# Attention over an adjacency matrix on eight cores: two early reads of the edges, later node blocks, a late wait for the last store

## The chip, the cores and the metric

The kernel runs on the 8 cores of one Trainium2 chip, each with its own 1,024 rows of the result. The metric is the device time in microseconds (us) of the slowest core, as the median of several runs.

## The reference

There are 8,192 nodes with 256 features each (`x`), and an 8,192 x 8,192 matrix of edges, 0 or 1 as int32. One graph attention layer, a residual and a layer norm:

```python
H = x @ W_fc + b_fc
scores = (H @ w_att[:256])[:, None] + (H @ w_att[256:])[None, :] + b_att
alpha = softmax(where(adj > 0, scores, -1e9), axis=1)
y = x + alpha @ H
out = (y - mean(y)) / sqrt(var(y) + 1e-5)
```

The source part of a score is the same for a whole row and drops out of the softmax, so a row of the result is a sum over its edges of exp(destination score) times x, divided by the sum of those exponentials, projected by `W_fc` at the end.

## The kernel before

Each core holds the transposed edges of its rows in 32 chunks of 1 MB: 16 blocks `b` of 512 nodes, in two halves `h` of 512 rows. The chunks run in the order `CHUNKS`: (0,0), (0,1), (1,0) and so on to (13,1), and then (14,0), (15,0), (14,1), (15,1). A chunk `n` is loaded by SyncE into one of five buffers `raw`, turned into an fp16 mask in two parts by ScalarE (`to_mask`), and multiplied on TensorE (`products`): 4 tiles of nodes `t`, 4 tiles of rows `i`, and the weighted nodes `G` in a high and a low fp16 part, 32 matmuls. The sums of half 0 stand in PSUM banks 0 to 3, those of half 1 in banks 4 to 7.

`G` is made block by block: VectorE scores the nodes (`scores`), and a power on GpSimd makes the weights `e` relative to the largest score so far, which is brought up to date in eight segments of blocks (1, 1, 2, 3, 3, 2, 2 and 2 blocks). For a segment VectorE reduces its scores and writes them as a diagonal (`start_top`), TensorE spreads that to all partitions into the free side of a bank (`broadcast_top`), and VectorE reduces it (`finish_top`). Then the sums so far are rescaled (`rescale_low` on VectorE for half 0, `rescale_high` on ScalarE for half 1), and ScalarE and VectorE write `high(b)` and `low(b)`.

All engines work through a list by chunk number that is written out by hand. `SCORE_AT`, `LOAD_AT`, `SPREAD_AT` and `ADD_AT` say at which chunk a block is scored, loaded and added to the sum of all nodes, and a segment's top spread. SyncE goes through the chunks about five ahead of the masks, since a buffer must be free before its next load; the loads of nodes stand in the same queue as the edges, ahead of chunk `LOAD_AT`'s edges. The sum of all nodes is folded, broadcast by `total_nodes` and kept as `prior`, which the rows' sums start from.

At the end, for each of eight row tiles `r`: VectorE adds `prior` (`sums`, written to `Zf`) and takes a reciprocal, TensorE transposes (`transpose_sums`), ScalarE copies (`transposed`), TensorE projects (`project`), and VectorE adds the residual and takes mean and variance (`end_of`). GpSimd adds epsilon, takes the power -1/2 and, for six tiles, makes a shift (`inverse_deviation`, `mean_shift`). ScalarE normalises tiles 0 to 5, VectorE tiles 6 and 7, and SyncE stores in four pieces. Tiles 0 to 3 are finished between the matmuls of the last two chunks (`between_steps`), tiles 4 to 7 after and between the last chunk's tiles (`between_tiles`). A flag, made from limits on the data, decides whether each engine branches to a general path, which doesn't happen with these inputs; SyncE waits for the stores before its branch, and all engines meet in the barrier that closes the block.

Of the kernel before, what the change touches and what calls it, by code (L numbers as in the profile page):

```python
# [16 lines left out]
P = 128  # L17
# [33 lines left out]
SECOND_OPENED = {AT[(SEG_START[s], 1)]: s for s in range(1, SEGS)}  # L51
PARTS = 2
# [7 lines left out]
EPS = 1e-5  # L60
NEG_INF = -1.0e9
# [13 lines left out]
SCORE_AT = (None, 0, 2, 2, 4, 4, 5, 9, 10, 11, 16, 17, 19, 20, 24, 25)  # L75
LOAD_AT = SCORE_AT[:NB - 2] + (25, 26)

# [3 lines left out]
SPREAD_AT = (None, 1, 3, 6, 12, 18, 21, 26)  # L81
SPREAD_BANK = (0, 0, 1, 4, 5, 6, 3, 7)
SPREADS = {n: s for s, n in enumerate(SPREAD_AT) if s}

# [6 lines left out]
def build(nc, x_nodes, adjT, W_att, out):  # L91
    with ExitStack() as ctx:
# [43 lines left out]
        stats = sb("stats", [P, RT, 6])  # L136
        mv = sb("mv", [P, RT, 2])
        var = sb("var", [P, RT])
# [5 lines left out]
        step_bias = sb("step_bias", [P, 1])  # L144
        banks = ctx.enter_context(nc.psum_tensor("banks", [P, 8, 512], F32))
# [3 lines left out]
        consts_in = sem("consts_in")  # L149
# [14 lines left out]
        rescaled = [sem("rescaled0"), sem("rescaled1")]  # L164
        xsum_set, fold_set, prior_mm, prior_set = sem("xsum_set"), sem("fold_set"), sem("prior_mm"), sem("prior_set")
# [3 lines left out]
        class Finish:  # L169


            def __init__(self, path):
# [3 lines left out]
                self.var_set, self.rstd_set, self.shift_set = sem(path + "_var_set"), sem(path + "_rstd_set"), sem(path + "_shift_set")  # L176
# [72 lines left out]
        def reciprocal(dve, f, r):  # L249
            dve.wait_ge(f.zf_set, r + 1)  # L250
            nc.vector.reciprocal(rden[:, r:r + 1], Zf[:, r % IT, D:E1]).then_inc(f.rden_set, 1)

        def residual(dve, f, r):
            dve.wait_ge(f.y_mm, r + 1)
            dve.wait_ge(f.rden_set, r + 1)
            nc.vector.scalar_tensor_tensor(out=y[:, r, :], in0=y_bank(r), scalar=rden[:, r:r + 1],  # L256
                                           in1=xb[:, r, :], op0=ALU.mult, op1=ALU.add).then_inc(f.y_set, 1)

        def moments(dve, f, r):
            dve.wait_ge(f.y_set, r + 1)  # L260
            nc.vector.bn_stats(stats[:, r, :], y[:, r, :]).then_inc(f.stats_set, 1)
# [43 lines left out]
        block = ctx.enter_context(nc.Block())  # L305
# [10 lines left out]
        def _(sp):  # L316
            ahead = sp.mark_branch_hint_location()

# [6 lines left out]
            for n, (b, h) in enumerate(CHUNKS):  # L325
# [11 lines left out]
                else:  # L337
                    sp.dma_start(raw[:, n % RAW, :], adjT[b, h]).then_inc(raw_in[n % RAW], 16)
            store(sp, fast, 0, IT, stored)
# [5 lines left out]
            sp.wait_ge(stored, 16 * 4)  # L345
# [11 lines left out]
        def _(pool):  # L357
# [10 lines left out]
            nc.gpsimd.memset(prior[:, D:E1], N * TINY).then_inc(const_set, 1)  # L368
            for column, bound in ((G_MAX, SCORE_MAX), (G_MIN, SCORE_MAX), (G_SRC, SCORE_MAX),
# [35 lines left out]
        def _(act):  # L405
            ahead = act.mark_branch_hint_location()
# [34 lines left out]

            act.wait_ge(const_set, CONSTANTS)
            nc.scalar.activation(warm[:, :], step_bias[:, :], ACT.Exp)
# [14 lines left out]
            for r in range(IT):  # L458
# [28 lines left out]
        def _(dve):  # L487
# [125 lines left out]
            def sums(r):  # L613
                dve.wait_ge(tile_done, r + 1)
                if r >= IT:
                    dve.wait_ge(fast.zt_mm, r - IT + 1)
                    dve.wait_ge(fast.rden_set, r - IT + 1)
# [20 lines left out]
            for n, (b, h) in enumerate(CHUNKS):  # L638
                if n in SPREADS:
# [5 lines left out]
                if n + 1 in OPENED:  # L645
# [3 lines left out]
                    low(after)  # L649
                if 0 <= n - SOURCE_SLOT < RT:  # L650
# [18 lines left out]
            for r in range(IT):  # L669
                sums(r)  # L670
                reciprocal(dve, fast, r)
# [3 lines left out]
            for r in range(IT, RT - 1):  # L675
                sums(r)
                reciprocal(dve, fast, r)
# [15 lines left out]
            with general_path(dve, ahead, "general_dve", again):  # L693
# [13 lines left out]
                for h in range(HALVES):  # L707
                    if h:
                        dve.wait_ge(slow.zt_mm, IT)
                        dve.wait_ge(slow.rden_set, IT)  # L710
# [32 lines left out]
                    for r in range(h * IT, (h + 1) * IT):  # L743
                        step(nc.vector.tensor_copy(Zf[:, r % IT, 0:D], bank(r % IT)[:, 0:D]))
                        nc.vector.tensor_copy(Zf[:, r % IT, D:E1], bank(IT + r % IT)[:, 0:1]).then_inc(slow.zf_set, 1)
                        reciprocal(dve, slow, r)
# [6 lines left out]
        def _(pe):  # L753
# [36 lines left out]
            def products(n):  # L790
                b, h = CHUNKS[n]
                s = segment_of(b)
                opens, last_block = b == SEG_START[s], b == NB - 1
                if n == 1:
                    pe.wait_ge(wvec_set, 2)
                if n - 1 in SPREADS:
                    pe.wait_ge(top_set, SPREADS[n - 1] + 1)
                if n == AT[(NB - LAST_BLOCKS, HALVES - 1)]:
# [7 lines left out]
                for t, i in pairs:  # L806
                    if h == 0 and (i == 0 or last_block):
# [57 lines left out]
            for n in range(1, NCH):  # L865
                if n in SPREADS:
# [73 lines left out]
```

## Time and profile before

| | |
|---|---|
| median of 3 runs | 159.45 us (158.89 to 159.46) |
| profiled execution, its own time | 159.0 us |
| its span, slowest core (core 0) | 157.2 us |
| spans of the cores | 155.7 to 157.2 us |
| TensorE busy | 138.7 us, 88% |
| VectorE, ScalarE, GpSimd busy | 73%, 72%, 18% |
| mean rate of the DMA queues | 277 GB/s over the span |

The span runs from the first instruction to the last on the slowest core; 1.8 us of the execution lie outside it. A busy share is an average over stages with different limits, so the rows below are by stage.

### The profile page before, as it was taken

How to read it: one execution, taken by the hardware profiler on the slowest of the kernel's cores; microseconds unless marked ns; L12 is line 12 of the kernel's file. 1: busy time of each engine (PE TensorE's matmuls, PEld its weight loads, DVE VectorE, ACT ScalarE, POOL GpSimd, SP SyncE). 2: the span in 40 equal slices, each digit the busy share in tenths (PEclk: the TensorE clock that was granted, in tenths of full speed). 3: DMA queues.
4: the chain of work that ended last, by engine and by line, in shares of the span. 5: the costliest groups of instructions: out<-in, count | busy, mean ns of one | idle time of the engine just before them, and what ended most of it. 6: DMA issues, size and time to landing. Idle time of an engine off the chain costs nothing.

```text
span 157.2 us, 3289 instructions; the slowest of 8 cores (155.7 to 157.2 us)
## 1 busy us (share of the span) xinstructions
PE 138.7 (88%) x1183; PEld 117.8 (75%) x1183; DVE 114.3 (73%) x401; ACT 112.7 (72%) x175; POOL 28.4 (18%) x58
## 2 busy tenths in 40 slices
PE   6988838969999987999999978999999999999930
PEld 6877626848888865888887856888888888887810
DVE  0289495199739497989899999374998994457780
ACT  3135659299998955998949488899888999633430
POOL 3400300310070000080000310130004300055270
PEclk9999995999999999999999999999999999999995
DMA  4999999999999999999999999999999991000325
GB/s 112 218 323 304 357 342 311 360 360 336 309 337 347 345 353 342 338 323 345 303 317 306 310 330 342 365 325 330 347 342 346 331 352 77 4 0 0 136 65 77
DMA packets 7650, 43.49 MB, mean 277 GB/s; under 512 B 848, under 2 KB 1104, under 8 KB 3536
## 3 DMA queue, kind: packets, MB, share of 16 engines
q1 hardware_dynamic: 7632, 43.26, 83.4%
q8 instruction: 10, 0.16, 0.4%
q14 instruction: 8, 0.07, 0.2%
HBM read 42.21 MB, written 1.05 MB: 275 GB/s over the span
## 4 chain that ended last, share of the span: by engine, by line
DMA 43%; PE 37%; ACT 9%; DVE 4%; POOL 2%; issue 2%; SPq 0%; ACTq 0%
DMA raw<-in_adjT 39%; PE banks L776 32%; ACT mask L439 6%; DMA x_all<-in_x_nodes 4%; PE banks L246 3%; ACT G L420 2%; POOL rstd L276 1%; PE banks L231 1%; DVE junk_dve L501 1%; DVE mask L632 1%; ACT banks L430 1%; PE banks L762 1%; POOL var L274 1%; DVE Zf L618 1%; PE banks L769 0%
## 5 line engine op out<-in xcount | busy, mean ns | idle before, releaser
L776 PE MATMUL banks<-G,mask 128*128 128x257 f16 x1024 | 119.3, 275 | 9.6 <-ACT mask L439 8.6
L776 PEld LDWEIGHTS banks<-G,mask 128*128 128x128 f16 x1024 | 99.0, 98 | 27.8 <-issue 10.0
L439 ACT ACTIVATE mask<-raw,step_bias 128x1024 f16<-128x1024 int32 x62 | 67.4, 1140 | 15.0 <-DMA raw<-in_adjT 15.0
L387 POOL TENSOR_TENSOR e<-euler,above 128x4 f32<-128x4 f32 (+1 forms) x15 | 17.5, 1179 | 99.8 <-DVE above L526 99.8
L420 ACT ACTIVATE G<-x_all,e 128x256 f16<-128x256 f32 x64 | 27.1, 496 | 4.1 <-POOL e L387 4.0
L541 DVE SCALAR_TENSOR_TENSOR G<-x_all,e,G 128x256 f16<-128x256 f32 x64 | 26.7, 481 | 4.5 <-ACT G L420 4.4
L501 DVE CUSTOM_DVE_ANT_0 junk_dve<-x_all,wd 128x256 bf16<-128x256 f32 x60 | 21.6, 421 | 0.3 <-DMA x_all<-in_x_nodes 0.3
L549 DVE TENSOR_SCALAR banks<-banks,e 128x257 f32<-128x257 f32 x28 | 11.7, 485 | 9.5 <-PE banks L776 6.7
L568 DVE TENSOR_TENSOR xsum<-xsum,x_all 128x1024 f32<-128x1024 f32 x14 | 17.1, 1220 | 0.0
L430 ACT ACTIVATE banks<-banks,e 128x257 f32<-128x257 f32 x28 | 10.7, 439 | 1.8 <-PE banks L776 1.8
L246 PE MATMUL banks<-consts,ZT 128*128 128x256 f32 x32 | 8.2, 382 | 0.0
L518 DVE TENSOR_REDUCE top<-banks 128x1 f32<-128x128 f32 x8 | 2.3, 290 | 7.8 <-PE banks L762 7.8
L238 ACT ACTIVATE ZT<-banks 128x256 f32<-128x256 f32 x8 | 3.1, 382 | 6.4 <-PE banks L231 6.4
L256 DVE SCALAR_TENSOR_TENSOR y<-banks,rden,xb 128x256 f32<-128x256 f32 x8 | 3.9, 481 | 4.9 <-PE banks L246 4.9
L758 PE MATMUL banks<-warm 128*128 128x128 f16 x71 | 6.1, 255 | 1.1 <-DVE warm L620 1.1
L758 PEld LDWEIGHTS banks<-warm 128*128 128x128 f16 x71 | 5.5, 117 | 1.1 <-DVE warm L620 1.1
L289 ACT ACTIVATE y<-y,shift_out,rstd 128x256 f32<-128x256 f32 x6 | 3.6, 596 | 3.5 <-POOL shift_out L284 3.5
L246 PEld LDWEIGHTS banks<-consts,ZT 128*128 128x128 f32 x32 | 5.5, 190 | 0.6
L274 POOL TENSOR_SCALAR var<-mv 128x1 f32<-128x1 f32 x8 | 1.9, 231 | 20.5 <-DVE mv L265 20.3
L501 DVE DVE_READ_ACCUMULATOR2_ANT s_dst<- 128x1 f32 x64 | 5.3, 83 | 0.0
L618 DVE TENSOR_TENSOR Zf<-prior,banks 128x257 f32<-128x257 f32 x8 | 3.3, 417 | 2.4 <-PE banks L776 2.4
L276 POOL TENSOR_TENSOR rstd<-var,mhalf 128x1 f32<-128x1 f32 x8 | 4.6, 573 | 0.7
(72 smaller groups left out, 66.3 us busy)
## 6 DMA issues: line engine op xcount, KB each, us to landing
raw<-in_adjT SPq DMA_DIRECT2D x32, 1024.0 KB, 16.3
x_all<-in_x_nodes SPq DMA_DIRECT2D x16, 512.0 KB, 17.2
out<-y SPq DMA_DIRECT2D x1, 512.0 KB, 3.0
consts<-in_W_att SPq DMA_DIRECT2D x1, 259.5 KB, 3.1
out<-y SPq DMA_DIRECT2D x1, 256.0 KB, 4.0
out<-y SPq DMA_DIRECT2D x2, 128.0 KB, 3.3
```

What stands on the lines that cost most here:

```text
L246: last = nc.tensor.matmul(y_bank(r), ZT[:, r % 2, k * P:(k + 1) * P], Wsb[:, k, :], start=(k == 0), stop=(k == KD - 1))
L276: nc.gpsimd.tensor_tensor(rstd[:, r:r + 1], var[:, r:r + 1], mhalf[:, :], ALU.pow).then_inc(f.rstd_set, 1)
L387: nc.gpsimd.tensor_tensor(e[:, cols], euler[:, 0:JT + with_factor], above[:, cols], ALU.pow).then_inc(e_set, 1)
L420: nc.scalar.activation(g_slot(b)[:, t, 0, 0:D], x_all[:, b * JT + t, :], ACT.Copy, scale=e[:, at:at + 1])\
L430: nc.scalar.activation(bank(r)[:, 0:E1], bank(r)[:, 0:E1], ACT.Copy, scale=e[:, rescale(s)])\
L439: nc.scalar.activation(mask[:, n % MSK, at], raw[:, n % RAW, at], ACT.Sigmoid, bias=step_bias[:, 0:1], scale=200.0).then_inc(mask_set, 1)
L501: nc.vector.tensor_tensor_reduce(out=junk_dve[:, t % 2, :], in0=x_all[:, t, :], in1=vector, scale=1.0, scalar=0.0, op0=ALU.mult, op1=ALU.a ...
L541: nc.vector.scalar_tensor_tensor(out=g[:, t, 1, 0:D], in0=x_all[:, j, :], scalar=e[:, at:at + 1], in1=g[:, t, 0, 0:D], op0=ALU.mult, op1=A ...
L549: nc.vector.tensor_scalar(bank(r)[:, 0:E1], bank(r)[:, 0:E1], e[:, rescale(s)], None, ALU.mult)\
L568: nc.vector.tensor_tensor(xsum[:, :, :], first, x_all[:, q * JT:(q + 1) * JT, :], ALU.add).then_inc(xsum_set, 1)
L758: nc.tensor.matmul(bank(5)[:, 0:P], warm16[:, :], warm16[:, :], start=True, stop=True)
L776: return nc.tensor.matmul(bank(h * IT + i)[:, 0:E1], mask[:, n % MSK, at:at + P], g_slot(b)[:, t, part, 0:E1], start=(b == 0 and t == 0 an ...
```

## The change

- ScalarE issues two small reads of the first edge chunk (16 rows of 32 bytes each, at its first and its last rows) before anything else, and waits for both ahead of its first activation.
- `LOAD_AT` of blocks 12, 13, 14 and 15 goes from chunks 19, 20, 25, 26 to 21, 22, 26, 27. The scores of these blocks go from 19, 20, 24, 25 to 20, 21, 25, 26, the spread of segment 6 from chunk 21 to 22 (into bank 4, whose side VectorE clears after segment 3), and that of segment 7 from the start of chunk 26 to before its last quarter. Block 15 is added to the sum one chunk later, and fold and `total_nodes` come one chunk later.
- The rescale of half 1 for the last segment goes on ScalarE from behind mask 29 to behind mask 30, followed by the first `transposed`.
- In the second half of the rows, each transposition and projection comes one tile later on TensorE; VectorE takes the sums of all four tiles first and one reciprocal for four tiles, in either half.
- Epsilon enters the variance as a third group of statistics that stands there from the start, so GpSimd's addition goes.
- SyncE waits for the stores behind the barrier, and its branch hint stands after the loads.

```diff
-SOURCE_SLOT, BIAS_SLOT, FOLD_SLOT, TOTAL_SLOT, GUARD_SLOT = 6, 12, 26, 28, 29
-ADD_AT = (None,) + tuple(min(q + 8, 20) for q in range(1, 11)) + (20, 22, 23, 26, 26)
-CONSTANTS = 12
+SOURCE_SLOT, BIAS_SLOT, FOLD_SLOT, TOTAL_SLOT, GUARD_SLOT = 6, 12, 27, 29, 29
+ADD_AT = (None,) + tuple(min(q + 8, 20) for q in range(1, 11)) + (20, 22, 23, 26, 27)
+CONSTANTS = 14
+TOUCHES = 16
...
-SCORE_AT = (None, 0, 2, 2, 4, 4, 5, 9, 10, 11, 16, 17, 19, 20, 24, 25)
-LOAD_AT = SCORE_AT[:NB - 2] + (25, 26)
-SPREAD_AT = (None, 1, 3, 6, 12, 18, 21, 26)
-SPREAD_BANK = (0, 0, 1, 4, 5, 6, 3, 7)
+SCORE_AT = (None, 0, 2, 2, 4, 4, 5, 9, 10, 11, 16, 17, 20, 21, 25, 26)
+LOAD_AT = SCORE_AT[:NB - 4] + (21, 22, 26, 27)
+SPREAD_AT = (None, (1, 0), (3, 0), (6, 0), (12, 0), (18, 0), (22, 0), (26, 3))
+SPREAD_BANK = (0, 0, 1, 4, 5, 6, 4, 7)
+ZEROED = 3
...
-            nc.gpsimd.tensor_scalar(var[:, r:r + 1], mv[:, r, 1:2], EPS, None, ALU.add).then_inc(f.var_set, 1)
-            pool.wait_ge(f.var_set, r + 1)
-            nc.gpsimd.tensor_tensor(rstd[:, r:r + 1], var[:, r:r + 1], mhalf[:, :], ALU.pow).then_inc(f.rstd_set, 1)
+            nc.gpsimd.tensor_tensor(rstd[:, r:r + 1], mv[:, r, 1:2], mhalf[:, :], ALU.pow).then_inc(f.rstd_set, 1)
...
             again = sp.value_load(flag[0:1, 0:1], min_val=0, max_val=1)
-            sp.wait_ge(stored, 16 * 4)
...
         def _(act):
+            act.dma_start(touch[:, 0, :], adjT[0, 0, 0:TOUCHES, 0:8]).then_inc(touched, 16)
+            act.dma_start(touch[:, 1, :], adjT[0, 0, P - TOUCHES:P, 0:8]).then_inc(touched, 16)
...
             act.wait_ge(const_set, CONSTANTS)
+            act.wait_ge(touched, 16 * 2)
             nc.scalar.activation(warm[:, :], step_bias[:, :], ACT.Exp)
...
-                if n + 1 in SECOND_OPENED:
+                if n + 1 in SECOND_OPENED and n + 1 != LAST_OPENED:
                     rescale_high(SECOND_OPENED[n + 1])
+                if n == LAST_OPENED:
+                    rescale_high(SEGS - 1)
+                    transposed(act, fast, 0)
...
+                if s == ZEROED:
+                    nc.vector.memset(side(SPREAD_BANK[s]), 0.0).then_inc(side_zeroed, 1)
...
-            for r in range(IT, RT - 1):
+            for r in range(IT, RT):
                 sums(r)
-                reciprocal(dve, fast, r)
-            residual(dve, fast, IT)
-            sums(RT - 1)
-            reciprocal(dve, fast, RT - 1)
-            moments(dve, fast, IT)
-            deviation(dve, fast, IT)
-            end_of(dve, fast, IT + 1)
+            reciprocals(dve, fast, 1)
+            for r in range(IT, RT - 2):
+                end_of(dve, fast, r)
...
-                if i >= 1:
-                    transpose_sums(pe, fast, IT + i - 1)
                 if i >= 2:
-                    project(pe, fast, IT + i - 2)
+                    transpose_sums(pe, fast, IT + i - 2)
+                if i >= 3:
+                    project(pe, fast, IT + i - 3)
...
+        body.close()
+        nc.sync.wait_ge(stored, 16 * 4)
```

The new `reciprocals` takes four tiles at once:

```python
def reciprocals(dve, f, h):
    dve.wait_ge(f.zf_set, (h + 1) * IT)
    nc.vector.reciprocal(rden[:, h * IT:(h + 1) * IT], Zf[:, :, D]).then_inc(f.rden_set, 1)
```

## Rows read from the trace of the kernel before

**Rows 1.** Busy time by stretch, core 0: start:end, length, engines, clock, DMA share, GB/s.

```profile
12.00:100.00 88.00, 78.62 (x680) 66.20 (x681) 71.07 (x255) 68.78 (x105) 12.21 (x11) 0.98 1.00 334
100.00:135.00 35.00, 34.84 (x314) 30.22 (x312) 26.82 (x89) 33.35 (x50) 5.25 (x4) 1.00 0.87 298
```

**Rows 2.** Timeline, chunks 17 to 21: start, length, engine, line, idle before and releaser.

```profile
83.67 3.73 PE L776 MATMUL banks<-G,mask 128*128 128x257 f16 x32 [0.21 <-ACT mask L439]
...
92.31 3.72 PE L776 MATMUL banks<-G,mask 128*128 128x257 f16 x32 [1.12 <-ACT mask L439]
...
96.74 3.72 PE L776 MATMUL banks<-G,mask 128*128 128x257 f16 x32 [0.71 <-ACT mask L439]
...
99.60 2.19 ACT L439 ACTIVATE mask<-raw,step_bias 128x1024 f16<-128x1024 int32 x2 [0.64 <-DMA raw<-in_adjT]
```

**Rows 3.** Chain that ended last, chunks 22 to 25: start, length, what.

```profile
104.57 14.39 PE banks L776 x128
```

**Rows 4.** DMA issued between 84.6 and 84.8 us (edge chunk 22), last number to landing.

```profile
raw<-in_adjT SPq DMA_DIRECT2D x1, 1024.0 KB, 17.2
```

**Rows 5.** Timeline, the last segment's top, from block 15's scores to chunk 28.

```profile
114.71 0.42 DVE L501 CUSTOM_DVE_ANT_0 junk_dve<-x_all,wd 128x256 bf16<-128x256 f32 x1 [0.27 <-DMA x_all<-in_x_nodes]
...
116.47 0.29 DVE L514 TENSOR_SCALAR diag<-ident,top_part 128x128 f32<-128x128 f32 x1
...
118.80 0.38 PE L762 MATMUL banks<-diag,ones 128*128 128x128 f32 x2
...
119.99 3.11 POOL L387 TENSOR_TENSOR e<-euler,above 128x5 f32<-128x5 f32 x2 [16.35 <-DVE above L526]
...
123.34 1.66 DVE L549 TENSOR_SCALAR banks<-banks,e 128x257 f32<-128x257 f32 x4
...
125.19 1.67 DVE L541 SCALAR_TENSOR_TENSOR G<-x_all,e,G 128x256 f16<-128x256 f32 x4
...
126.72 8.17 PE L776 MATMUL banks<-G,mask 128*128 128x257 f16 x72
```

**Rows 6.** Costliest groups, the power on GpSimd: busy us, mean ns of one, idle before.

```profile
L387 POOL TENSOR_TENSOR e<-euler,above 128x4 f32<-128x4 f32 (+1 forms) x15 | 17.5, 1179 | 99.8 <-DVE above L526 99.8
```

**Rows 7.** Chain that ended last, from tile 4's sums to the end.

```profile
144.17 0.43 DVE Zf L618
...
147.19 0.43 DVE Zf L618
...
148.44 0.24 POOL var L274
...
152.27 0.59 POOL rstd L276
...
152.88 0.41 DVE y L294
```

**Rows 8.** Timeline, the last row tile's mean and variance on VectorE.

```profile
151.40 0.18 DVE L265 BATCH_NORM_AGGREGATE mv<-stats 128x2 f32<-128x6 f32 x1
```

**Rows 9.** Branch (L310) and closing barrier (L92): duration ns, first and last start.

```profile
L310 SPq COMPARE_BRANCH  x1: 59/59/59, 156.4 to 156.4; - x1
...
L92 PEldq EVENT_SEMAPHORE  x1: 51/51/51, 157.1 to 157.1; - x1
```

**Rows 10.** Busy time by stretch, core 0, the start of the loads.

```profile
4.00:5.50 1.50, 1.45 (x9) 1.42 (x10) 0.91 (x4) 0.71 (x2) 1.42 (x4) 1.00 0.72 66
...
12.00:20.00 8.00, 6.94 (x59) 5.68 (x60) 5.89 (x25) 5.17 (x9) 1.21 (x1) 1.00 1.00 338
```

**Rows 11.** Timeline, ScalarE's first table, the copies of the weights, and chunk 2.

```profile
0.80 1.28 ACT L443 ACT_TABLE_LOAD   x1 [0.80 <-PEq L931]
...
4.75 0.81 ACT L446 ACTIVATE WT<-banks 128x256 f32<-128x256 f32 x2 [2.45 <-PE banks L844]
...
23.99 5.04 PE L776 MATMUL banks<-G,mask 128*128 128x257 f16 x32 [2.99 <-ACT mask L439]
```

**Rows 12.** DMA issued between 1.75 and 1.9 us (edge chunk 0), last number to landing.

```profile
raw<-in_adjT SPq DMA_DIRECT2D x1, 1024.0 KB, 8.8
```

More of the change, by code:

```diff
@@ L70, in segment_of @@
     return max(s for s in range(SEGS) if SEG_START[s] <= b)
-SCORE_AT = (None, 0, 2, 2, 4, 4, 5, 9, 10, 11, 16, 17, 19, 20, 24, 25)
-LOAD_AT = SCORE_AT[:NB - 2] + (25, 26)
-SPREAD_AT = (None, 1, 3, 6, 12, 18, 21, 26)
-SPREAD_BANK = (0, 0, 1, 4, 5, 6, 3, 7)
-SPREADS = {n: s for s, n in enumerate(SPREAD_AT) if s}
+SCORE_AT = (None, 0, 2, 2, 4, 4, 5, 9, 10, 11, 16, 17, 20, 21, 25, 26)
[3 more added lines that the diff above has]
+ZEROED = 3
+SPREADS = {n: s for s, (n, t) in enumerate(SPREAD_AT[1:], 1)}
 TOTAL_PIECES = ((4, 0, SIDE - E1), (5, SIDE - E1, 2 * (SIDE - E1)), (6, 2 * (SIDE - E1), D))
@@ L147, in build @@
         batt = consts[:, BATT_COL:BATT_COL + 1]
-        consts_in = sem("consts_in")
+        consts_in, touched = sem("consts_in"), sem("touched")
         wt_mm, wt_set, wt_bias_set = sem("wt_mm"), sem("wt_set"), sem("wt_bias_set")
@@ L175, in __init__ @@
                 self.y_set, self.stats_set, self.mv_set = sem(path + "_y_set"), sem(path + "_stats_set"), sem(path + "_mv_set")
-                self.var_set, self.rstd_set, self.shift_set = sem(path + "_var_set"), sem(path + "_rstd_set"), sem(path + "_shift_set")
+                self.rstd_set, self.shift_set = sem(path + "_rstd_set"), sem(path + "_shift_set")
                 self.out_dve, self.out_act = sem(path + "_out_dve"), sem(path + "_out_act")
@@ L247, in project @@
             last.then_inc(f.y_mm, 1)
-        def reciprocal(dve, f, r):
-            dve.wait_ge(f.zf_set, r + 1)
-            nc.vector.reciprocal(rden[:, r:r + 1], Zf[:, r % IT, D:E1]).then_inc(f.rden_set, 1)
+        def reciprocals(dve, f, h):
+            dve.wait_ge(f.zf_set, (h + 1) * IT)
+            nc.vector.reciprocal(rden[:, h * IT:(h + 1) * IT], Zf[:, :, D]).then_inc(f.rden_set, 1)
         def residual(dve, f, r):
             dve.wait_ge(f.y_mm, r + 1)
-            dve.wait_ge(f.rden_set, r + 1)
+            dve.wait_ge(f.rden_set, r // IT + 1)
             nc.vector.scalar_tensor_tensor(out=y[:, r, :], in0=y_bank(r), scalar=rden[:, r:r + 1],
@@ L303, in store @@
             sp.dma_start(out[:, r0 * D:r1 * D], y[:, r0:r1, :].rearrange("p r d -> p (r d)")).then_inc(done, 16)
-        block = ctx.enter_context(nc.Block())
+        body = ExitStack()
+        block = body.enter_context(nc.Block())
         @contextmanager
@@ L338, in _ @@
                     sp.dma_start(raw[:, n % RAW, :], adjT[b, h]).then_inc(raw_in[n % RAW], 16)
+            ahead = sp.mark_branch_hint_location()
             store(sp, fast, 0, IT, stored)
@@ L453, in _ @@
                     to_mask(n)
-                if n + 1 in SECOND_OPENED:
+                if n + 1 in SECOND_OPENED and n + 1 != LAST_OPENED:
                     rescale_high(SECOND_OPENED[n + 1])
+                if n == LAST_OPENED:
+                    rescale_high(SEGS - 1)
+                    transposed(act, fast, 0)
                 if n + 1 in OPENED:
                     high(OPENED[n + 1])
-            for r in range(IT):
+            for r in range(1, IT):
                 transposed(act, fast, r)
@@ L638, in _ @@
             for n, (b, h) in enumerate(CHUNKS):
-                if n in SPREADS:
+                at_start = n in SPREADS and SPREAD_AT[SPREADS[n]][1] == 0
+                if at_start:
                     finish_top(SPREADS[n])
@@ L649, in _ @@
                     low(after)
+                if n in SPREADS and not at_start:
+                    finish_top(SPREADS[n])
                 if 0 <= n - SOURCE_SLOT < RT:
@@ L745, in _ @@
                         nc.vector.tensor_copy(Zf[:, r % IT, D:E1], bank(IT + r % IT)[:, 0:1]).then_inc(slow.zf_set, 1)
-                        reciprocal(dve, slow, r)
+                    reciprocals(dve, slow, h)
                     for r in range(h * IT, (h + 1) * IT):
@@ L793, in products @@
                 opens, last_block = b == SEG_START[s], b == NB - 1
+                if n in SPREADS and SPREAD_AT[SPREADS[n]][1] == 0:
+                    broadcast_top(SPREADS[n])
+                if n == TOTAL_SLOT:
+                    total_nodes()
                 if n == 1:
@@ L797, in products @@
                     pe.wait_ge(top_set, SPREADS[n - 1] + 1)
+                    if SPREADS[n - 1] == ZEROED:
+                        pe.wait_ge(side_zeroed, 1)
                 if n == AT[(NB - LAST_BLOCKS, HALVES - 1)]:
@@ L806, in products @@
                 for t, i in pairs:
+                    if t and i == 0 and n in SPREADS and SPREAD_AT[SPREADS[n]][1] == t:
+                        broadcast_top(SPREADS[n])
                     if h == 0 and (i == 0 or last_block):
```

28 lines of the change are left out of this document (15 added, 13 removed).

## The prediction

> **What bounds the kernel now.** I read the busy time by stretch first [rows 1]. From 12 to 100 us the 16 DMA engines are full (share 1.00, 334 GB/s), while TensorE is busy 78.62 of 88 us: about 9.4 us of gaps, so this stretch goes at the pace of the loads. From 100 to 135 us TensorE is busy 34.84 of 35 us and sets the pace itself. Behind that comes a chain of small steps [rows 7] and a store.
>
> Next, the order of time around the hand-over from loads to TensorE [rows 2]. A chunk is 32 matmuls. Chunk 17 starts at 83.67 and chunk 18 follows without a wait; chunk 19 waits 1.12 us, chunk 20 0.71 us, and chunk 21 starts 1.2 us after its mask does, at 99.60 + 1.2 = 100.8. Each of these waits is for a mask, and the mask at 99.60 for edges (0.64 us). From chunk 22 on, at 104.57, the chain of work runs in one piece over TensorE [rows 3]: 14.39 us for four chunks, which start 3.56 us apart. So a load that is late before chunk 22 costs the end; one late afterwards costs only if it uses up the lead of the masks.
>
> **Nodes later.** Blocks 12 and 13 of nodes leave the places ahead of edge chunks 19 and 20 for 21 and 22; blocks 14 and 15 go one chunk later, to 26 and 27. The queue of loads is one, so order is arrival. A block of nodes is 512 KB: at 338 GB/s [rows 10] 1.55 us, an edge chunk 3.1 us. Edges 19 come 1.55 us earlier, 20 by 3.1, 21 by 1.55, 22 as before. Then the waits of chunks 19 and 20 are gone: with 0.22 us for one broadcast, TensorE is ready for chunk 21 at 83.67 + 0.22 + 4 x 3.56 = 98.1. Edges 21 land near 98.05 and their mask lets it start 1.2 us later, 99.25. Chunk 22 is ready at 99.25 + 3.56 + 0.22 = 103.0; its edges, issued at 84.7, landed 17.2 us later at 101.9 [rows 4] and still do, so it starts at 103.1 instead of 104.57: 1.5 us won. Nobody on VectorE should miss the nodes: block 13 is scored in chunk 21's turn, by my estimate at 100 to 101.4 us, and what hangs on it is wanted at 103.1.
>
> What is late next is the last segment's top. Today block 15 lands at 114.7, its scores and the diagonal take until 116.47 + 0.29, 2.05 us, and the broadcast waits only for TensorE, 118.80 [rows 5]. Afterwards block 15 stands behind edge chunk 26, 3.1 us later: 117.8, diagonal ready at 119.9. Chunk 26 starts at 103.1 + 4 x 3.56 = 117.3, and the broadcast was put before its last quarter, after 24 of its 32 matmuls or 2.67 us: 120.0. That just meets. From the broadcast to the power on GpSimd are 1.2 us (118.80 to 119.99). A power has a mean of 1179 ns [rows 6], the first one here at most 1.93 (the pair's 3.11 less a mean one, with two additions of VectorE beside it). From the rescale on VectorE to the start of the low tiles it is 1.85 us (123.34 to 125.19), and the first of four that take 1.67 needs about 0.4 to 0.5 [rows 5]. Sum 4.6 to 5.5 us, against 0.22 + 0.89 + 3.56 = 4.67 that TensorE has to do. So chunk 28 waits 0 to 0.8 us; I take 0.4, the middle, since one addition instead of two stands beside it. That gives chunk 28 at 125.1 (126.72 before).
>
> The node total (0.58 us on TensorE) then goes ahead of chunk 29 instead of 28, and the fold of the sums lies between the low tiles of blocks 14 and 15 on VectorE. That brings chunk 29 to 129.45 against 126.72 + 3.56 = 130.28. ScalarE now has the power's result later, and the last rescale comes behind mask 30: by its own durations it releases chunk 30's first tiles a few tenths late. Of the 1.5 us I keep 0.5 at chunk 30; the bounds are 0 and 1.5. Hidden are the clearing of a side bank on VectorE, by the lead of TensorE's other work there (as long as one more short instruction on it makes no chunk wait), the two more constants on GpSimd, by the wait for the weights, and SyncE's node issues at their new places, since SyncE waits for masks anyway. The longer input of the variance step I cost at nothing: three more columns.
>
> **The tail.** Before, TensorE went from tile 4's sums at 144.17 to tile 7's at 147.19, 3.02 us, because it stopped for each tile's sums [rows 7]. Now each transposition comes one tile later: three tiles of 4 matmuls, each 4 x 14.39/128 = 0.45 [rows 3], two short transpositions and nothing to wait for, about 1.55 us. But the first projection then ends about where it did, so VectorE's four row groups, the last of which ends at 151.58 [rows 8], come only some 0.25 us earlier (my estimate: the sum and reciprocal that stood between the first group's steps now stand ahead of them). GpSimd's chain is what gains: four additions of 0.24 with 0.07 behind each leave it, 4 x 0.31 = 1.24 us of the 4.4 from 148.44 to 152.86 [rows 7]. Bound by VectorE instead, the last power starts 0.1 us after 151.33, ends at 152.0, and the last normalisation, which follows a check on VectorE, at 152.45 instead of 153.29. I take 0.85 us; 0.45 if the merged reciprocal, which now waits for all four sums, is on the path.
>
> **The end.** The last store is down when SyncE branches, at 156.4; the last engine leaves the barrier at 157.2 with the span [rows 9]. Some 0.75 us come after the store today. Behind the change the branch and barrier run while the store is under way, and they are over before it as long as it takes longer than they do. I take 0.75; 0 if what follows the program grows by as much.
>
> **The two touches.** From 4.0 to 5.5 us the loads move 66 GB/s, against 338 later [rows 10]. That is 1.5 x (1 - 66/338) = 1.2 us of loading lost, on the slowest core, and since the loads set the pace to chunk 22, an earlier start of all of them comes through. Whether the pause belongs to the edges' first read the trace can't say: three tensors are met for the first time there. Bounds: 0 and 1.2; I take a third, 0.4. Their own two issues on ScalarE cost nothing: it waits until 4.75 [rows 11] for the transposed weights. The new wait, though, stands ahead of its first activation, perhaps of the table too. Queued behind are the weights' copies, for which TensorE's attention vectors and then VectorE's first scores wait.
>
> The Trainium skill (DMA: Bandwidth & Descriptors, "Issuing engines are not separate DMA queues") says that DMAs of every issuing engine run on the same 16 DMA engines and interleave. By that rule a pause met by the touches would be met ahead of the weights instead, the term would be 0 and the sum 0.4 us higher. All loads of this trace go through SyncE's queue, so no row here shows two queues side by side.
>
> **Sum.** 0.5 + 0.85 + 0.75 + 0.4 = 2.5 us. The profiled execution took 159.0 (157.2 and 1.8 outside): 156.5. The median of the runs, 159.45, lies 0.45 above it: 156.95. I say 156.8. The runs before spread over 0.57 us, so about 0.5%, 0.8 us, is what can be told from no change.
>
> **Rivals.** *The touches change nothing*: loads start as now, 0.4 us more, 157.2. For it: the pause may belong to the nodes or the weights, which are not touched. Against it: the edges are most of what is loaded. *The whole pause goes*, 1.2 instead of 0.4: 156.0, or 155.5 if chunk 28 doesn't wait either. *The last top comes late*: the diagonal meets its broadcast with 0.1 us to spare. If block 15 lands 1.5 us later than I worked out, TensorE stands in chunk 26 for it, the front's 0.5 is gone, 0.9 more is lost, and the time is 158.2. Against it: the queue keeps its order, and block 15 only changes places with edge chunk 26 in it. *The touches hold ScalarE*, the one on the other side: if their 32-byte rows land only with the first edge chunk, 8.8 us after issue [rows 12], near 10.0 us, then a table load of 1.28 us and the first activation [rows 11] put the copies at about 11.5 instead of 4.75, 6.75 us late. TensorE has 2.99 us of wait at chunk 2 to take that from [rows 11]; 3.75 us are left: 156.8 + 0.4 + 3.75 = 161.0. It costs from a landing near 6.2 us on, and turns the result to slower near 9.3. Against it: nothing is queued ahead of them on ScalarE.
>
> **Chances.** Forecast 0.42 (its own range 156.2 to 157.1), touches without effect 0.27, the whole pause gone 0.10, late top 0.13, ScalarE held 0.05, and 0.03 that terms cancel to no change. Faster by over 0.5% (below 158.65) are the first three and 0.08 of the fourth: 0.87. Within 0.5% are the fourth's rest and two thirds of the last, 0.07; slower are ScalarE held and its third, 0.06. The range 155.5 to 158.2 leaves out the last two and the edges of the others.
>
> **What would show it.** Right: no wait of TensorE for a mask at chunks 19 and 20, a short one at 21 and at 28; the additions on GpSimd gone and VectorE's row groups back to back to the end; the span ending within 0.1 us of the last store's landing; more than 66 GB/s between 4 and 5.5 us. Wrong: TensorE idle inside chunk 26 behind the diagonal, the copies of the weights behind the touches, or a time outside the span of more than 1.8 us.

## The result, and the profile after

The changed kernel took 157.0 us, median of 6 runs (156.46 to 157.41), against 158.89 (158.04 to 159.46) for the kernel before beside it: ratio 0.9882, interval 0.9845 to 0.9919, 1.9 us less. In the runs told below it was 156.67 against 159.01: 0.9860 (0.9818 to 0.9902), 2.3 us less. The profiled execution took 156.82, with a span of 155.4 on core 6, the slowest, and so 1.4 us outside the span (1.8 before). Forecast were 156.8 and 2.5 us. The ratios leave out three runs of the experiments below, which took 2 to 7% longer while the cores of one die showed a lower clock.

The busy time by stretch, after, core 6, with the columns of [rows 1]:

```profile
12.00:100.00 88.00, 82.16 (x748) 70.24 (x746) 72.69 (x261) 72.84 (x112) 12.20 (x11) 1.00 1.00 332
100.00:135.00 35.00, 32.70 (x293) 28.18 (x291) 26.58 (x87) 29.25 (x44) 5.96 (x4) 1.00 0.87 299
```

Up to 100 us TensorE is busy for 3.5 us more, with the loads at nearly the same rate (332 GB/s, 334 before). But 2.75 of these aren't work won: the wait for the early reads holds TensorE back at the start, and so 44 of its warm-up matmuls, whose results nobody uses, fall behind 12 us, where there were none before:

```profile
12.00:100.00 88.00, 2.75 (x44) 2.50 (x43) 1.00 1.00 332
```

Of the chunks' own matmuls, 690 lie in this stretch, and 670 on core 0 before: nearly two thirds of a chunk, some 2.2 us at 3.56 us a chunk. Their busy time grows by only 0.56 us (77.90 to 78.46), as the mean clock was 0.98 before and is 1.00. From 100 to 135 TensorE is no longer full: 32.70 of 35 us, 34.84 before. What the first stretch won, the second gave back. The chain that ended last shows where:

```profile
101.75 1.16 ACT mask L448
...
103.04 17.06 PE banks L790 x152
120.10 0.24 PE banks L776 x2
120.36 0.30 DVE top L531
...
121.13 2.99 POOL e L394 x2
...
124.42 0.50 ACT G L429
124.92 1.04 ACT mask L448
...
126.21 3.72 PE banks L790 x32
129.93 0.56 PE banks L783 x6
```

Chunk 22 starts at 103.04 (104.57 in [rows 3]). But where one piece over TensorE used to run on, the chain now leaves it at the last broadcast, 120.10, goes over GpSimd's power and ScalarE's `high` tiles to a mask, and is back at chunk 28 at 126.21 (126.72 in [rows 5]). Then comes the node total, 0.56 us, which used to stand ahead of chunk 28.

To see this on every core, here are the starts of chunks as means of the eight cores, from the profiled execution of each kernel (us), then the time from chunk 30's start to the last store's issue, and from the last store's landing to the span's end:

| kernel | 22 | 26 | 28 | 30 | 30 to issue | landing to end |
|---|---|---|---|---|---|---|
| before | 103.70 | 118.18 | 125.89 | 133.01 | 19.56 | 0.77 |
| after | 102.29 | 116.65 | 125.70 | 133.41 | 18.63 | 0.03 |
| after, run again | 101.87 | 116.37 | 125.34 | 133.05 | 18.63 | 0.03 |

The front, as this text calls the chunks, wins 1.4 us at chunk 22 in the first pair and is 0.4 behind at chunk 30. Beside the change run again, three kernels with the old front on the same chip (`tail_alone`, `hint_alone`, `wait_alone`) have chunk 22 at 103.87 to 104.22 and chunk 30 at 133.27 to 133.57: there 2.0 to 2.4 us are won, and 0.2 to 0.5 are left. From chunk 26 to chunk 30 the change takes 16.7 to 16.8 us, where it took 14.8; 0.24 of that is the broadcast, which used to stand ahead of chunk 26. The tail keeps 0.93 us, 0.84 of them behind chunk 31's start (11.59 us to the issue instead of 12.43), and the end 0.74.

### The profile page after: what moved, and what is told of

It is laid out like the page before. It is cut to its first block, busy times and chain, and to the rows that moved or that the text cites. A ratio compares the mean times of both kernels' runs of the same rounds, so it can differ in the third digit from the quotient of the medians.

```text
span 155.4 us, 3282 instructions; the slowest of 8 cores (154.5 to 155.4 us)
## 1 busy us (share of the span) xinstructions
PE 138.7 (89%) x1183; PEld 118.5 (76%) x1183; DVE 113.6 (73%) x396; ACT 112.5 (72%) x175; POOL 27.2 (17%) x52
## 3 DMA queue, kind: packets, MB, share of 16 engines
HBM read 42.21 MB, written 1.05 MB: 278 GB/s over the span
## 4 chain that ended last, share of the span: by engine, by line
DMA 33%; PE 27%; ACT 12%; DVE 9%; POOL 4%; issue 3%; ACTq 0%; POOLq 0%
DMA raw<-in_adjT 33%; PE banks L790 20%; ACT mask L448 8%; PE banks L254 4%; POOL e L394 3%; ACT G L429 3%; DVE junk_dve L514 2%; DVE G L556 1%; PE banks L239 1%; DVE banks L564 1%; ACT banks L439 1%; PE banks L776 1%; DVE y L264 1%; DVE top L531 1%; DVE stats L269 1%
## 5 line engine op out<-in xcount | busy, mean ns | idle before, releaser
L790 PE MATMUL banks<-G,mask 128*128 128x257 f16 x1024 | 117.6, 273 | 7.6 <-ACT mask L448 6.7
L394 POOL TENSOR_TENSOR e<-euler,above 128x4 f32<-128x4 f32 (+1 forms) x15 | 18.2, 1225 | 99.7 <-DVE above L541 99.7
L429 ACT ACTIVATE G<-x_all,e 128x256 f16<-128x256 f32 x64 | 27.2, 498 | 6.0 <-POOL e L394 4.9
L282 POOL TENSOR_TENSOR rstd<-mv,mhalf 128x1 f32<-128x1 f32 x8 | 4.5, 558 | 21.3 <-DVE mv L273 21.3
L873 PE MATMUL banks<-WT,wcol 128*128 128x257 f32 x8 | 3.8, 651 | 1.6 <-ACT WT L456 1.6
```

Source lines behind the costliest of these rows:

```text
L394: nc.gpsimd.tensor_tensor(e[:, cols], euler[:, 0:JT + with_factor], above[:, cols], ALU.pow).then_inc(e_set, 1)
L429: nc.scalar.activation(g_slot(b)[:, t, 0, 0:D], x_all[:, b * JT + t, :], ACT.Copy, scale=e[:, at:at + 1])\
L790: return nc.tensor.matmul(bank(h * IT + i)[:, 0:E1], mask[:, n % MSK, at:at + P], g_slot(b)[:, t, part, 0:E1], start=(b == 0 and t == 0 an ...
```

## The experiments

The ratios are to the kernel before on the same chip, in the same runs; its median was 162.05 us beside `end_alone`, `nodes_before_notouch`, `no_touch` and `touch_unwaited`, 159.01 beside `after_again`, `scalar_held`, `spread_2_no_touch` and `last_blocks_old`, and 159.20 beside the other four. Microseconds saved are worked out from the ratios unless medians are named.

### The end alone, its two halves, and the tail alone

`end_alone` is the kernel before with SyncE's wait behind the barrier and its hint behind the loads; `wait_alone` has the first of the two, `hint_alone` the second.

```diff
-            sp.wait_ge(stored, 16 * 4)
...
+        body.close()
+        nc.sync.wait_ge(stored, 16 * 4)
```

> The kernel before with one part of the change alone: SyncE waits for the stores behind the barrier (and its branch hint stands after the loads). Theory A (branch and barrier, 0.75 us, now run beside the last store): 0.7 to 0.8 us faster than before, and the span ends within 0.1 us of the last store's landing. Rival (what follows the program waits for the same store and takes as long as ever): the span 0.75 us shorter, the time the same.

> The kernel before with SyncE's wait for the stores behind the barrier, and its branch hint where it was. The prediction put the end at 0.75 us, all inside the span. The end as a whole (wait and hint) measured 1.2 us, of which about 0.4 lie outside the span. If the wait is what shortens both, this is 1.2 us faster, and the time outside the span falls from 1.8 to 1.4. If the hint has the 0.4, it is 0.75 us faster and 1.8 us stay outside.

> The kernel before with SyncE's branch hint behind the loads instead of ahead of them, and its wait for the stores where it was. If the hint is worth nothing: equal within 0.3 us, branch and barrier taking as long as before behind the last landing, 0.75 us. If it has the 0.4 us that the end gained outside the span: 0.4 us faster.

Measured: `end_alone` 0.9925 (0.9896 to 0.9954), 1.2 us less; `wait_alone` 0.9931 (0.9899 to 0.9963), 1.1 less; `hint_alone` 1.0002 (0.9976 to 1.0028), nothing. So the wait has it all. In the spans it is the 0.75 us that was forecast. The rest lies outside: the kernel before has 1.8 us outside its span in every run beside these (1.76 to 1.94), `hint_alone` too (mean 1.82), `end_alone` 1.42 in the mean of 8 runs, one of which has 1.79. In the runs of `wait_alone` the time outside takes two values, six times 1.31 to 1.48 and three times 1.75 to 1.81. Its profiled run is one of the three. Barrier, then SyncE's last wait (duration ns, first and last start), first `wait_alone`, then `end_alone`, whose profiled run has 1.4 us outside:

```profile
L903 SPq EVENT_SEMAPHORE  x1: 17/17/17, 156.3 to 156.3; - x1
...
L904 SPq EVENT_SEMAPHORE  x1: 17/17/17, 156.4 to 156.4; - x1
```

```profile
L902 SPq EVENT_SEMAPHORE  x1: 17/17/17, 157.1 to 157.1; - x1
...
L903 SPq EVENT_SEMAPHORE  x1: 17/17/17, 158.2 to 158.2; - x1
```

Where the last store was down by the time the barrier was over (0.1 us between the two), 1.8 us stayed outside; where SyncE stood 1.1 us longer than the other engines, 1.4. All 14 profiled executions sort in this way on their slowest core: up to 0.1 us between the other engines' end and SyncE's, 1.7 to 1.85 outside; 0.7 us and more, 1.3 to 1.5. That would fit if the four other engines' share of what follows the program ran under SyncE's wait. What it is that follows, no row shows, so this is argued and not shown.

`tail_alone` is the kernel before with the new order of transpositions and projections, the sums first, one reciprocal for four tiles and epsilon among the statistics; the last rescale on ScalarE stays behind mask 29.

> The kernel before with the tail alone: transpositions and projections one tile later, sums first, one reciprocal for four tiles, epsilon as a third group of statistics; nodes, end and touches as before. The prediction's working: 0.85 us less, bounds 0.45 and 1.2. In the trace, from the start of chunk 30 to the last store's issue 19.5 to 18.6 us, 0.85 shorter, and the last matmul 1.45 earlier. Rival: the tail is worth its whole 1.45 us on TensorE.

Measured 0.9908 (0.9882 to 0.9934), 1.5 us less, interval 1.05 to 1.9. GpSimd behind the last row tiles (start, length, idle before):

```profile
150.32 0.55 POOL L282 TENSOR_TENSOR rstd<-mv,mhalf 128x1 f32<-128x1 f32 x1 [0.18 <-DVE mv L273]
...
152.81 0.61 POOL L282 TENSOR_TENSOR rstd<-mv,mhalf 128x1 f32<-128x1 f32 x1 [0.51 <-DVE mv L273]
```

The additions are gone, and each power waits for VectorE's mean and variance, as forecast. But in the traces the way from chunk 30 to the last issue is 19.08 us in the mean of the cores, only 0.48 less than before, and 18.63 in the change. Most of the last step isn't ScalarE's order behind mask 30. VectorE's third row group, core 5:

```profile
150.49 0.48 DVE L264 SCALAR_TENSOR_TENSOR y<-banks,rden,xb 128x256 f32<-128x256 f32 x1 [0.25 <-issue]
```

It starts 1.42 us behind the second group's start, after 0.25 us in which VectorE waits for nothing that the profile shows; in the change the groups start 1.09 apart. All eight cores have this, here and in `nodes_before_notouch`, and no core of the other kernels. It makes 0.34 us. These two have the new tail with the old nodes and ScalarE's old order; why the pause stands there is open. ScalarE's order is left with 0.1: chunk 31 starts 7.14 us behind chunk 30 here and 7.04 in the change. The measured 1.5 is more than these rows hold. The last store took 2.1 us to land in that profile, 3.0 in that of before and 2.5 in those of `wait_alone` and `hint_alone`; these are means of eight cores, and whether that is the tail's doing or chance stays open.

### Tail and end, without and with the nodes later

`nodes_before_notouch` is the change without the two reads and with the blocks of nodes, scores, tops and ScalarE's last rescale where they were, so tail and end without ScalarE's new order. `no_touch` is the change without the two reads and their wait.

```diff
-            act.dma_start(touch[:, 0, :], adjT[0, 0, 0:TOUCHES, 0:8]).then_inc(touched, 16)
-            act.dma_start(touch[:, 1, :], adjT[0, 0, P - TOUCHES:P, 0:8]).then_inc(touched, 16)
...
-            act.wait_ge(touched, 16 * 2)
```

> The changed kernel with the node blocks, scores, spreads, fold and last rescale at their old places and without the two touches: only the tail and the end are changed. Theory A: 0.85 + 0.75 = 1.6 us faster than before; the last store is issued about 6.15 us after the last matmul of the chunks, where it was at 6.2 before, but that matmul comes 1.45 us sooner after chunk 31's start. Rival (the tail is given back to the wait for the projections): 0.75 us faster, from the end alone.

> The changed kernel without the two touches and their wait; all else as in the change. Theory A (the touches move no byte earlier and only hold ScalarE, whose delay is used up before chunk 11): the same time as the changed kernel, 157.0 or 1.9 us faster than the kernel before; the copies of the weights at 4.7 us again and chunk 0 near 12.4, edges 1 landing near 16. Rival (the touches make the loads 0.4 us or more earlier): 0.4 us slower than the changed kernel, 1.5 us faster than before.

Measured: tail and end 159.62 us, 0.9845 (0.9803 to 0.9887), so 1.8 to 3.2 us less, over the 1.6 of theory A; with the nodes later 159.42, 0.9854 (0.9812 to 0.9896). The nodes later and ScalarE's order together are worth nothing that can be told. In the traces chunk 22 comes from 105.68 to 104.32 (means of eight cores), 1.4 us, but chunk 30 is at 135.85 against 135.38, 0.5 later.

The trace of `nodes_before_notouch` doesn't show its tail's gain: from chunk 30 to the last issue it takes 19.59 us, as before (19.56), and `no_touch` 18.63. Of these 0.96, 0.34 are the third row group again. The rest lies between the starts of chunks 30 and 31: 7.66 us in the mean of the cores and 8.16 at most, 7.04 on every core of `no_touch`. With the rescale behind mask 29, masks 30 and 31 stand on ScalarE ahead of the first copies of the sums, for which TensorE then waits, on core 1:

```profile
139.54 1.13 PE L254 MATMUL banks<-consts,ZT 128*128 128x256 f32 x4 [0.53 <-ACT ZT L246]
```

So here ScalarE's order gives back about what the nodes lose. Between the nodes and that order the pair of runs can't tell, since it differs in both. And `no_touch` is no slower against the kernel before than the change is (0.9882 and 0.9860), so the reads are worth nothing that can be told either.

### The two reads kept, their wait moved to ScalarE's end

> The changed kernel with the touches, but ScalarE waits for them only at its very end. Theory A: ScalarE's copies of the weights start near 4.8 us instead of 7.4, and the time is that of the changed kernel within 0.3 us, since the loads set the pace to chunk 22 either way. Rival (the hold on ScalarE costs something that the touches win back): 0.4 us or more faster than the changed kernel.

Measured 159.83, 0.9857 (0.9827 to 0.9887), like `no_touch`. Early on ScalarE, after (core 6), then `touch_unwaited` (core 5):

```profile
0.72 0.41 ACTq L413 DMA_DIRECT2D touch<-in_adjT  x1
1.17 0.44 ACTq L414 DMA_DIRECT2D touch<-in_adjT  x1
5.71 1.28 ACT L453 ACT_TABLE_LOAD   x1 [5.71 <-DMA touch<-in_adjT]
...
7.11 0.64 ACT L456 ACTIVATE WT<-banks 128x256 f32<-128x256 f32 x2
```

```profile
1.72 1.28 ACT L452 ACT_TABLE_LOAD   x1 [1.72 <-issue]
...
5.13 0.81 ACT L455 ACTIVATE WT<-banks 128x256 f32<-128x256 f32 x2 [1.92 <-PE banks L866]
```

With the wait, the table stands behind the second read, and the weights' copies start at 7.11 instead of 4.75 [rows 11]. And the loads, after: the stretch of the pause on core 6, and the first edge chunk (last number to landing):

```profile
4.00:5.50 1.50, 1.01 (x6) 0.98 (x7) 0.91 (x4) 0.00 (x0) 0.99 (x3) 1.00 0.98 221
```

```profile
raw<-in_adjT SPq DMA_DIRECT2D x1, 1024.0 KB, 9.0
```

The stretch shows 221 GB/s, 66 in [rows 10]; yet the first chunk lands 9.0 us behind its issue, 8.8 before [rows 12], and over the first 16 us the eight cores load 248 GB/s in the mean, against 250 before and 244 in `no_touch`. The 66 stood for core 0 alone: on the other seven the same stretch of before has 123 to 246. But the reads do fill it. Each of the eleven profiled executions without them, that of before among them, has one to three cores under 90 GB/s there (38, 38 and 52 in `no_touch`); on the 24 cores of the three with them the least is 117. It brought nothing: the first edge chunk lands 8.8 to 9.2 us behind its issue with the reads and 8.6 to 9.4 without (means of eight cores).

### The first activation held until the first edge chunk has landed

```diff
-            act.wait_ge(touched, 16 * 2)
+            act.wait_ge(raw0_in, 16)
```

> The change without the two early reads, with ScalarE's first activation waiting for the whole first edge chunk instead, which lands near 9 to 10 us: the rival in which the reads hold ScalarE, made on purpose. The prediction's working: the copies of the weights start near 11.5 instead of 4.75, chunk 2 has 2.99 us of wait to give, and the time is 3.75 us above the change. Other theory: the loads set the pace until chunk 22 and five buffers hold edges ahead, so that TensorE catches up behind chunk 2; chunk 11 starts as before and the time is that of the change within 0.5 us.

Beside it ran the changed kernel itself, `after_again`:

> The changed kernel itself, on the chip of the three runs beside it. If the two early reads are worth nothing, as the run without them showed on another chip, it stands level with the same kernel less the reads: some 1.2 to 1.5% under the kernel before, about 2 us. If they are worth the 0.4 us of the prediction, it is 0.4 us faster than without.

Measured: `after_again` 156.67, 0.9860 (0.9818 to 0.9902); `scalar_held` 159.18, 1.0016 (0.9990 to 1.0042): 2.5 us above the change, between the two theories. ScalarE and TensorE of `scalar_held`, core 4:

```profile
11.74 0.64 ACT L454 ACTIVATE WT<-banks 128x256 f32<-128x256 f32 x2
```

```profile
30.86 3.72 PE L788 MATMUL banks<-G,mask 128*128 128x257 f16 x32 [1.55 <-ACT mask L446]
...
90.73 14.40 PE L788 MATMUL banks<-G,mask 128*128 128x257 f16 x128
```

The copies start at 11.74, where the rival put 11.5, and chunk 2 at 30.3 in the mean of the cores, 5.2 us behind the change. At chunk 11 3.6 us of that are left, at chunk 22 2.7, at chunk 30 2.4. On core 4 TensorE takes no wait near chunk 22 any more; so the rival's mechanism stands, and its slack was larger than chunk 2's wait, because the waits near chunk 22 give some back too.

### The last top earlier, by its broadcast or by its blocks

`spread_2_no_touch` broadcasts before the third quarter of chunk 26; `last_blocks_old` (run again as `last_blocks_again`) leaves blocks 14 and 15 and the last top where they were, with 12 and 13 later. Both are without the reads.

```diff
-... (22, 0), (26, 3))
+... (22, 0), (26, 2))
```

```diff
-SCORE_AT = (None, 0, 2, 2, 4, 4, 5, 9, 10, 11, 16, 17, 20, 21, 25, 26)
-LOAD_AT = SCORE_AT[:NB - 4] + (21, 22, 26, 27)
+SCORE_AT = (None, 0, 2, 2, 4, 4, 5, 9, 10, 11, 16, 17, 20, 21, 24, 25)
+LOAD_AT = SCORE_AT[:NB - 4] + (21, 22, 25, 26)
...
-... (22, 0), (26, 3))
+... (22, 0), (26, 0))
```

> The change without the two early reads, with the last segment's broadcast before the third quarter of chunk 26 instead of the last, 0.9 us earlier. Theory A (the last segment's top comes late because the chain from the broadcast is longer than what TensorE has left to do): chunk 28's wait of 0.5 to 1.2 us shrinks to 0 to 0.4, chunk 30 starts about 0.5 us earlier, and the time is 0.5 us below the change. Theory B (the diagonal is what comes last, so the broadcast only stands waiting in chunk 26): TensorE idles in chunk 26 for about as much as chunk 28 gains, and the time is equal.

> The change without the two early reads, with only blocks 12 and 13 of nodes later; blocks 14 and 15 loaded and scored, and the last top spread, where they were before. By the prediction's working the front then gives its 1.5 us at chunk 22 and keeps them, since the power of the last segment is ready before chunk 28 needs it: chunk 30 is 1.0 us earlier than with all four blocks later, and the time 1.0 us lower. Rival: edges 26 land a node block (1.55 us) later than with all four blocks moved, chunk 26 or 27 waits for its mask, and the gain is used up there: equal within 0.3 us.

> The change without the two early reads and with blocks 14 and 15 of nodes and the last top where they were, once more: the fastest median so far by 0.16 us, on the interval of one chip. If the 0.7 us that its chunk 30 starts earlier come through to the end, it is at least 1.5% under the kernel before here too, at or under 0.985; if it was chance, it is at 0.986 to 0.99.

Measured: `spread_2_no_touch` 0.9895 (0.9844 to 0.9945), not faster than the change. From chunk 26 to 28 it takes 8.4 to 9.3 us by core, 8.9 to 9.1 in the change beside it. TensorE of core 2, then ScalarE:

```profile
120.21 0.49 PE L773 MATMUL banks<-diag,ones 128*128 128x128 f32 x2 [0.55 <-DVE diag L524]
120.54 1.94 PE L787 MATMUL banks<-G,mask 128*128 128x257 f16 x16
123.19 5.06 PE L787 MATMUL banks<-G,mask 128*128 128x257 f16 x42 [0.70 <-ACT mask L446]
```

```profile
121.89 2.19 ACT L446 ACTIVATE mask<-raw,step_bias 128x1024 f16<-128x1024 int32 x2 [3.28 <-DMA raw<-in_adjT]
```

Here the broadcast comes 0.9 us too early for the diagonal (0.55 idle inside chunk 26), and chunk 27 waits 0.70 for a mask whose edges, behind block 15 in the queue as in the change, are late. Three chains meet within 0.7 us there; moving one exposes the next. The two theories are each true on some cores.

`last_blocks_old` 156.51, 0.9850 (0.9808 to 0.9893), and again 156.52, 0.9821 (0.9796 to 0.9846). ScalarE of its core 6, then TensorE:

```profile
116.40 2.19 ACT L446 ACTIVATE mask<-raw,step_bias 128x1024 f16<-128x1024 int32 x2 [0.74 <-DMA raw<-in_adjT]
...
122.00 1.69 ACT L427 ACTIVATE G<-x_all,e 128x256 f16<-128x256 f32 x4
123.60 2.17 ACT L446 ACTIVATE mask<-raw,step_bias 128x1024 f16<-128x1024 int32 x2
```

```profile
116.64 0.38 PE L773 MATMUL banks<-diag,ones 128*128 128x128 f32 x2
117.69 9.57 PE L787 MATMUL banks<-G,mask 128*128 128x257 f16 x83 [0.66 <-ACT mask L446]
```

Now chunk 26 waits for its edges, which stand one block later in the queue (the rival's point), and its broadcast is done inside that wait. But chunks 26 to 28 run on in one piece: 7.2 us in the mean, not 9.0. In the first profile chunk 30 starts at 132.23, 0.8 us before the change's on that chip; in the second, whose execution took 157.78, at 133.43, 0.4 behind it. The time is 0.1 to 0.2 us under the change's 156.67; by the medians of its two comparisons it is 2.5 and 2.7 us under the kernel before, the change 1.9 and 2.3. So it beats the kernel before, and has the lowest median of what was run; the intervals overlap the change's.

## Why the prediction was nearly right, and where it was not

| term | forecast | in the traces | in the runs |
|---|---|---|---|
| nodes later | 0.5 | -0.5 to +0.5 (chunk 30, means above) | none that can be told, with ScalarE's order |
| tail | 0.85 | 0.93 with ScalarE's order | 1.05 to 1.9 alone, without it |
| end | 0.75 | 0.74 in the span, 0.4 outside | 1.1, 1.2 |
| touches | 0.4 | 0 | none that can be told |
| sum | 2.5 | 2.1 with 0 for the nodes | 1.9, 2.3 |

The sum held because two terms that weren't there, 0.9 us, were half made up by the 0.4 us outside the span that was forecast at nothing. That is luck. So in part is the nearness of 156.8 to 157.0: the forecast was worked out from a kernel before at 159.45, which took 158.89 beside the change, and 2.5 us less than that would be 156.4.

**Chunks 19 to 22: right at chunk 22.** Forecast were chunk 22 at 103.1 and 1.5 us won; it is 103.04 on the slowest core, and 1.4 are won in the means of the first pair. Of the waits on the way, the working had 1.15 us at chunk 21 (98.1 to 99.25) and 0.1 at chunk 22; they are 0.42 and 1.02, both for masks.

**The last top: the diagonal in time, what is late behind it missed.** This is the step that failed in the front: "So chunk 28 waits 0 to 0.8 us; I take 0.4." The working followed VectorE's side of the chain to the low tiles. The timeline after, core 6:

```profile
116.86 0.42 DVE L514 CUSTOM_DVE_ANT_0 junk_dve<-x_all,wd 128x256 bf16<-128x256 f32 x1 [0.67 <-DMA x_all<-in_x_nodes]
...
118.62 0.29 DVE L527 TENSOR_SCALAR diag<-ident,top_part 128x128 f32<-128x128 f32 x1
...
119.94 0.38 PE L776 MATMUL banks<-diag,ones 128*128 128x128 f32 x2
120.00 2.19 ACT L448 ACTIVATE mask<-raw,step_bias 128x1024 f16<-128x1024 int32 x2 [2.16 <-DMA raw<-in_adjT]
...
121.13 2.98 POOL L394 TENSOR_TENSOR e<-euler,above 128x5 f32<-128x5 f32 x2 [15.31 <-DVE above L541]
...
123.16 1.67 DVE L564 TENSOR_SCALAR banks<-banks,e 128x257 f32<-128x257 f32 x4 [1.05 <-POOL e L394]
123.21 1.71 ACT L429 ACTIVATE G<-x_all,e 128x256 f16<-128x256 f32 x4 [1.02 <-issue]
...
124.82 2.17 ACT L448 ACTIVATE mask<-raw,step_bias 128x1024 f16<-128x1024 int32 x2
...
125.03 1.67 DVE L556 SCALAR_TENSOR_TENSOR G<-x_all,e,G 128x256 f16<-128x256 f32 x4
...
126.21 1.05 PE L790 MATMUL banks<-G,mask 128*128 128x257 f16 x8 [1.20 <-ACT mask L448]
```

The diagonal is ready at 118.91, a microsecond before TensorE gets to the broadcast at 119.94 (forecast 120.0), so that rival didn't come true. VectorE's side goes nearly as worked out, at the upper end of its sum: power to rescale 2.03 (taken as at most 1.93), rescale to low tiles 1.87 (1.85), first tile at about 125.5 by the same estimate. But on ScalarE mask 28 is queued behind the four `high` tiles of block 14, and these wait for the same power (it ends at 123.13, and the wait on ScalarE's queue at 123.17): 123.21, 1.6 us of tiles, 1.04 for the mask's first part, 126.0. The wait was 1.20 us here; with the shorter ones around it TensorE stood for 1.6 (126.21 - 117.27 from chunk 26 to 28, less 2 x 3.56 for two chunks and 0.24 for the broadcast). So 1.6 us, where the working took 0.4, used up what chunk 22 had won; the broadcast and the node total (0.59) stand between chunk 22 and chunk 30 in both kernels. `last_blocks_old`, whose power comes earlier against chunk 28, has none of it. Whether making mask 28 ahead of the `high` tiles would save the rest wasn't tried; by VectorE's side it could be 0.7 us at most (126.21 less 125.5).

**Node total: right; the rescale put behind mask 30: wrong.** It moved from between chunks 26 and 28 to between 28 and 30, which takes 7.71 us instead of 7.12. The working's 129.45 for chunk 29 is 0.2 above its own terms (125.1 + 3.56 + 0.58); measured is 130.35. It also counted ScalarE's last rescale behind mask 30 as a few tenths lost. That was wrong: the change takes 7.04 us from chunk 30 to chunk 31 on every core, and the old order 7.04 to 8.16 by core and kernel.

**Tail: right in kind and size.** After, core 6:

```profile
149.15 0.49 DVE y L264
...
151.19 0.21 DVE mv L273
...
151.46 0.63 POOL rstd L282
152.11 0.41 DVE y L300
```

VectorE's last group ends at 151.40 (forecast 151.33; 151.58 in [rows 8]), one power follows, and the last normalisation ends at 152.52 (152.11 + 0.41), 0.77 before that of [rows 7] and 0.07 behind the forecast's 152.45. It starts 0.02 behind the power's end, which so releases it. The 0.85 us is thus met in the whole, though in the two kernels without ScalarE's new order the pause on VectorE takes 0.34 of it.

**End: mis-sized by what lies outside.** SyncE branches at 153.8 and stands at the wait until the span's end, with the last landing 0.03 us before it:

```profile
L317 SPq COMPARE_BRANCH  x1: 59/59/59, 153.8 to 153.8; - x1
```

```profile
L923 SPq EVENT_SEMAPHORE  x1: 17/17/17, 155.4 to 155.4; - x1
```

0.74 us in the span, as taken; the text allowed for what follows to grow, and it shrank by 0.4.

**Touches: the other step that missed.** "Bounds: 0 and 1.2; I take a third, 0.4", from a pause read on one core, on the reason that "an earlier start of all of them comes through". The sign that was named for it came, more than 66 GB/s (117 to 362 by core), but the start wasn't earlier: the first edge chunk landed no sooner (9.0 us behind its issue, 8.8 before). The rival without effect, 157.2, describes what happened to this term. As the prediction read the rule of the Trainium skill (DMA: Bandwidth & Descriptors, "Issuing engines are not separate DMA queues"), the term was 0, and the runs agree: 0.9854 without the reads, 0.9882 and 0.9860 with them.

**ScalarE held: the mechanism right, the price too high.** Made on purpose it cost 2.5 us, not 3.75. The reads as they are delay the copies by 2.4 us, one of the named signs of being wrong, and cost nothing: chunk 11 starts at 61.1 in the mean, 61.2 before.

## What to carry to other kernels

When an early stage is made faster, follow every engine that the next late result releases, not only the one that the old chain ran through: here the mask stood behind tiles that waited for the same power. Read a pause in the loads on all cores before giving it a price, and ask whether a later landing moves when it is filled: here it was filled, and none did. When a part is run alone, check in its trace that the stretch it should shorten is shorter, as another wait can hide the gain. A wait for the last store can stand behind the closing barrier, where it lets the other engines finish; it paid 0.75 us in the span and up to 0.4 outside it.

## What the runs showed of the hardware

Two reads of 512 bytes, issued at 0.72 and 1.17 us, took a median of 3.9 us to land on core 6, and the second was down only at 5.6; ScalarE's table load (1.28 us), which stands at 0.80 in [rows 11] and at 1.72 in `touch_unwaited`, came at 5.71, behind the wait for them.

TensorE's granted clock fell early in the kernel before on four of eight cores (0.50 to 0.56 of full speed from 23.4 to 27.2 us), behind waits of 2.87 to 3.36 us ahead of chunk 2; core 2 waited 3.06 there and kept 1.00. `no_touch` shows the same on four cores; its core 0, then core 6 of the change (TensorE's chunk 2 with the wait before it, and below the stretch of `no_touch`, with the columns of [rows 1]):

```profile
24.69 4.67 PE L787 MATMUL banks<-G,mask 128*128 128x257 f16 x21 [3.51 <-ACT mask L446]
```

```profile
25.47 3.72 PE L790 MATMUL banks<-G,mask 128*128 128x257 f16 x32 [1.55 <-ACT mask L448]
```

```profile
23.40:27.20 3.80, 2.51 (x12) 1.79 (x13) 2.98 (x18) 3.80 (x7) 0.00 (x0) 0.53 1.00 318
```

After an idle time of 3.51 us the clock was granted at 0.53, near the lower of its two levels (1.2 GHz); after 1.55 us, since the wait for the reads put chunks 0 and 1 later, chunk 2 ran at the upper one (2.4 GHz) in 3.72 us. On all cores of the change that wait is 1.55 to 2.04 us, and the stretch has 1.00. The chunks behind it didn't move by it: in the kernel before, chunk 11 starts at 61.1 us in the mean of the four cores whose clock fell and at 61.3 on the others.
